# Plain float32 in place of split products for attention and the last graph product

### Which function is being tuned?

```python
# x (32, 256, 512), adj (256, 256); all float32
x = layernorm(x + L0(x))     # z_l, z_g, v = x W; two Gram graphs, masked; (K v) W_O
for wq, wk, bm in (L1, L2):  # graph attention over the 512 features
    q = einsum('c,bcn->bn', wq, x);  k = einsum('c,bcn->bn', wk, x)
    s = q[:, None, :] + k[:, :, None]
    att = softmax(where(s > 0, s, 0.01 * s), axis=-1)
    agg = einsum('bcn,bmn->bcm', x, att)
    x = layernorm(x + relu(einsum('oc,bcm->bom', adj, agg) + bm[None, :, None]))
x = layernorm(x + einsum('bnf,nm->bmf', x, adj) + bias)
```

### What was edited?

Attention (the graph product y, the product u) and the last graph product are no longer split. Their operands are used as float32, with one plain float32 matmul (two passes of TensorE in the profile, as the denominators have before) in place of three. The high and low copies of x, y, the attention tiles and the adjacency go, with their stages on ScalarE, VectorE and GpSimd. The sum of the attention tiles on GpSimd goes too: each of the four tiles is multiplied with ones on TensorE, into one accumulator. ScalarE copies y out of its accumulator, and the query and key columns are read from that copy. The layers write x1 and x2 in turn. TensorE's list of stages is as before, the others lose stages. The first layer's projections, Gram products and value products stay split.

```diff
-        aq_h, aq_l = sb("aq_h", [P, NT, AQ], F32R), sb("aq_l", [P, NT, AQ], F32R)
-        a2_h, a2_l = sb("a2_h", [P, NT, N], F32R), sb("a2_l", [P, NT, N], F32R)
+        aq, a2 = sb("aq", [P, NT, AQ]), sb("a2", [P, NT, N])
...
-        y_h = [sb("y_h", [P, 2, KD, YW], F32R), wg_y_h]
-        y_l = [sb("y_l", [P, 2, KD, YW], F32R), wg_y_l]
-        qk = sb("qk", [P, PAIRS, 2, KD, 2])
+        y_out = [sb("y_out", [P, 2, KD, YW]), sb("y_out_late", [P, 2, KD, YW], over="wg_h")]
...
-                for j in range(NT):
-                    if layer == 0:
-                        pe.wait_ge(x_lo[0][j].sem, x_lo[0][j].after(pair, (("KVN", "KVL")[j], h)))
-                        if first(pair):
-                            pe.wait_ge(consts_dve.sem, consts_dve.after(0, ("SM", 1)))
-                    else:
-                        pe.wait_ge(x_lo[1][j].sem, x_lo[1][j].after(pair, (("NRM", "LOW")[j], 0, h)))
+                wait_normed(pair, layer, h)
                 m = slice(0, YW) if layer == 0 else slice(2, 2 + YW)
                 for i in (0, 1) if which == "YA" else (2, 3):
                     b = yb[i % 2]
                     take(b, pair, (which, layer, h))
-                    c = slice(i * P, (i + 1) * P)
-                    split_product(b.t[:, 0:YW], [(x_h[pair][:, NT * h + t, c], x_l[pair][:, NT * h + t, c], aq_h[:, t, m], aq_l[:, t, m])
-                                                 for t in range(NT)], True, True).then_inc(b.full, 1)
+                    for t in range(NT):
+                        mm = pe.matmul(b.t[:, 0:YW], x_of(pair, layer)[:, NT * h + t, i * P:(i + 1) * P], aq[:, t, m],
+                                       start=t == 0, stop=t == NT - 1)
+                    mm.then_inc(b.full, 1)
...
-            def product(pair, layer, h, ot, i):
-                n, m = att_set(pair, h), y_cols(layer, ot)
-                return split_product(u_banks(pair, h)[ot].t[:],
-                                     [(y_h[pair][:, h, i, m], y_l[pair][:, h, i, m], att_h[n][:, i, :], att_l[n][:, i, :])],
-                                     i == 0, i == KD - 1)
-
             def apply(pair, layer, h, c):
-                if c == 0:
-                    for i in (0, 1):
-                        low, stage = ((att_lo_0, "AL"), (att_lo_1, "AN"))[i]
-                        pe.wait_ge(low.sem, low.after(pair, (stage, layer, h)))
-                        for ot in range(NT):
-                            if i == 0:
-                                take(u_banks(pair, h)[ot], pair, ("U", layer, h, 1))
-                            product(pair, layer, h, ot, i)
-                else:
-                    pe.wait_ge(att_lo_2.sem, att_lo_2.after(pair, ("AM", layer, h)))
-                    for ot in range(NT):
-                        for i in (2, 3):
-                            if (ot, i) == (0, 3):
-                                pe.wait_ge(att_lo_3.sem, att_lo_3.after(pair, ("AP", layer, h)))
-                            mm = product(pair, layer, h, ot, i)
-                        mm.then_inc(u_banks(pair, h)[ot].full, 1)
+                n = att_set(pair, h)
+                for i in (2 * c, 2 * c + 1):
+                    pe.wait_ge(att_val.sem, att_val.after(pair, ("AV", layer, h, c), i % 2 + 1))
+                    for ot, b in enumerate(u_banks(pair, h)):
+                        if i == 0:
+                            take(b, pair, ("U", layer, h, 1))
+                        mm = pe.matmul(b.t[:], y_out[pair][:, h, i, y_cols(layer, ot)], att[n][:, i, :],
+                                       start=i == 0, stop=i == KD - 1)
+                        if i == KD - 1:
+                            mm.then_inc(b.full, 1)
 
             def den(pair, layer, h):
 
                 take(yb[0], pair, ("DEN", layer, h))
-                pe.wait_ge(summed.sem, summed.after(pair, ("DS", layer, h)))
                 n = att_set(pair, h)
-                pe.matmul(yb[0].t[:], f32(ones[:]), den_sum[n][:], start=True, stop=True).then_inc(yb[0].full, 1)
+                for i in range(KD):
+                    pe.wait_ge(att_val.sem, att_val.after(pair, ("AV", layer, h, i // 2), i % 2 + 1))
+                    mm = pe.matmul(yb[0].t[:], f32(ones[:]), att[n][:, i, :], start=i == 0, stop=i == KD - 1)
+                mm.then_inc(yb[0].full, 1)
...
+                wait_normed(pair, 2, h)
                 for mt, b in enumerate(u_banks(pair, h)):
-                    c = slice(mt * P, (mt + 1) * P)
-                    split_product(b.t[:], [(a2_h[:, t, c], a2_l[:, t, c], x_h[pair][:, NT * h + t, :], x_l[pair][:, NT * h + t, :])
-                                           for t in range(NT)], False, True).then_inc(b.full, 1)
+                    for t in range(NT):
+                        mm = pe.matmul(b.t[:], a2[:, t, mt * P:(mt + 1) * P], x_after(pair, 1)[:, NT * h + t, :],
+                                       start=False, stop=t == NT - 1)
+                    mm.then_inc(b.full, 1)
...
-            def x_split(s, pair, stat_key, key, h, src):
-                act.wait_ge(rstd_known[s].sem, rstd_known[s].after(pair, stat_key))
-                normalise_1(s, pair, stat_key, h, src)
-                for j in range(NT):
-                    done = (normed, normed_1)[j][s]
-                    act.wait_ge(done.sem, done.after(pair, key))
-                    nc.scalar.activation(x_h[pair][:, NT * h + j, :], src[:, NT * h + j, :], ACT.Copy).then_inc(x_hi[s].sem, 1)
-
             def kvn(pair, h):
-                x_split(0, pair, ("KV", h), ("KVN", h), h, x1[pair])
+                act.wait_ge(rstd_known[0].sem, rstd_known[0].after(pair, ("KV", h)))
+                normalise_1(0, pair, ("KV", h), h, x1[pair])
 
             def y(pair, layer, h, which):
                 for i in (0, 1) if which == "YA" else (2, 3):
                     b = yb[i % 2]
                     act.wait_ge(b.full, b.filled(pair, (which, layer, h)))
...
-                    nc.scalar.activation(qk[:, pair, h, i, :], b.t[:, q_cols(layer)], ACT.Copy).then_inc(qk_cols.sem, 1)
-
                     if i == 0 and layer == 1:
                         act.wait_ge(u_banks(pair, h)[1].full, u_banks(pair, h)[1].filled(pair, ("U", 0, h, 1)))
-                    nc.scalar.activation(y_h[pair][:, h, i, :], b.t[:, 0:YW], ACT.Copy).then_inc(y_hi.sem, 1)
+                    nc.scalar.activation(y_out[pair][:, h, i, :], b.t[:, 0:YW], ACT.Copy).then_inc(b.free, 1)
...
-            def att_split(pair, layer, h, c):
-                n = att_set(pair, h)
-
-                last = before(pair, layer, h)
-                if last and c == 0:
-                    used = u_banks(last[0], last[2])[1]
-                    act.wait_ge(used.full, used.filled(last[0], ("U",) + last[1:] + (1,)))
-                for i in (2 * c, 2 * c + 1):
-                    act.wait_ge(att_val.sem, att_val.after(pair, ("AV", layer, h, c), i % 2 + 1))
-                    nc.scalar.activation(att_h[n][:, i, :], att[n][:, i, :], ACT.Copy).then_inc(att_hi.sem, 1)
...
-            def low(s, pair, key, h, src):
-                dve.wait_ge(x_hi[s].sem, x_hi[s].after(pair, key, 2))
-                t = NT * h + 1
-                nc.vector.tensor_tensor(x_l[pair][:, t, :], src[:, t, :], f32(x_h[pair][:, t, :]), sub).then_inc(x_lo[s][1].sem, 1)
...
-            def y(pair, layer, h, which):
-                if which == "YB":
-
-                    for part in ("YA", "YB"):
-                        dve.wait_ge(qk_cols.sem, qk_cols.after(pair, (part, layer, h)))
-                    nc.vector.reduce_max(q_most[:, pair, h, :], qk[:, pair, h, :, 0], AX_X).then_inc(q_top.sem, 1)
-                for i in (0, 1) if which == "YA" else (2, 3):
-                    b = yb[i % 2]
-                    dve.wait_ge(y_hi.sem, y_hi.after(pair, (which, layer, h), i % 2 + 1))
-                    nc.vector.tensor_tensor(y_l[pair][:, h, i, :], b.t[:, 0:YW], f32(y_h[pair][:, h, i, :]), sub).then_inc(b.free, 1)
+            def q_most_of(pair, layer, h):
+
+                for b in yb:
+                    dve.wait_ge(b.free, b.read(pair, ("YB", layer, h)))
+                nc.vector.reduce_max(q_most[:, pair, h, :], y_out[pair][:, h, :, q_at(layer)], AX_X).then_inc(q_top.sem, 1)
...
-            def low_tile(pair, layer, h, i):
-                n, c = att_set(pair, h), i // 2
-                dve.wait_ge(att_hi.sem, att_hi.after(pair, ("AH", layer, h, c), i % 2 + 1))
-                return nc.vector.tensor_tensor(att_l[n][:, i, :], att[n][:, i, :], f32(att_h[n][:, i, :]), sub)
-
-            def att_low_0(pair, layer, h):
-                low_tile(pair, layer, h, 0).then_inc(att_lo_0.sem, 1)
...
-            def sums(pair, layer, h):
-                n = att_set(pair, h)
-
-                last = before(pair, layer, h)
-                if last:
-                    pool.wait_ge(yb[0].full, yb[0].filled(last[0], ("DEN",) + last[1:]))
```

(163 more changed lines are left out.)

54 lines of the change are left out of this document (10 added, 44 removed).

### What did one profiled run look like?

The page is one execution under the profiler, slowest core; times in us unless marked ns, Lnnn a source line. Parts: engine busy times, 40 slices in busy tenths (PEclk is TensorE's granted clock), DMA queues, the critical chain, the costliest instruction groups (busy, mean ns, idle before and its releaser), DMA issues.

```text
span 280.8 us, 3717 instructions; the slowest of 8 cores (274.5 to 280.8 us)
## 1 busy us (share of the span) xinstructions
PE 234.5 (84%) x1256; PEld 195.7 (70%) x1256; DVE 205.6 (73%) x448; ACT 143.5 (51%) x342; POOL 116.4 (41%) x88
## 2 busy tenths in 40 slices
PE   1999499999999999998897689679857589969870
PEld 1788398899998899987676467547636458637640
DVE  1485942206827865779689959998995988999994
ACT  4464602123454059566269558449358355338442
POOL 2470000005332125117924388697821929493210
PEclk9999979999999999999799869799997659988995
DMA  6999200003000000002200000000000000000108
GB/s 163 252 294 258 91 0 0 2 0 77 2 0 2 0 2 0 4 0 47 103 0 4 0 0 2 2 0 0 0 0 0 4 0 1 0 2 35 39 19 205
DMA packets 6468, 11.32 MB, mean 40 GB/s; under 512 B 1201, under 2 KB 1841, under 8 KB 6450
## 3 DMA queue, kind: packets, MB, share of 16 engines
q1 hardware_dynamic: 6450, 11.09, 14.3%
HBM read 8.99 MB, written 2.10 MB: 39 GB/s over the span
## 4 chain that ended last, share of the span: by engine, by line
PE 39%; DVE 39%; issue 8%; SPq 5%; ACT 4%; DMA 3%; DVEq 0%; ACTq 0%
PE bank_p L467 18%; PE bank_g L467 11%; DVE att L1092 5%; PE bank_y L467 4%; DMA u<-in_adjq 3%; DVE stats L1120 3%; DVE x L1117 3%; DVE x_late L1117 2%; PE bank_u L467 2%; DVE u L1109 2%; DVE stats L1143 2%; DVE att_l L1098 2%; DVE x_l L1026 2%; SPq L423 2%; DVE qs L1078 2%
## 5 line engine op out<-in xcount | busy, mean ns | idle before, releaser
L1208 POOL TENSOR_TENSOR xt_l<-xt_in,xt_h 128x512 fp32r<-128x512 f32 x6 | 7.7, 1284 | 50.2 <-ACT xt_h L740 50.2
L790 ACT ACTIVATE log_var<-mean_var,eps_col 128x2 f32<-128x2 f32 x16 | 4.7, 294 | 41.5 <-DVE mean_var L1124 18.3
L1092 DVE TENSOR_SCALAR att<-k_exp,ab 128x512 f32<-128x512 f32 x32 | 22.3, 753 | 3.4 <-ACT k_exp L845 3.1
L467 PE MATMUL bank_g<-z_h 128*128 128x256 f32 x64 | 19.1, 298 | 3.6 <-DVE wv_l L919 3.6
L1199 POOL TENSOR_TENSOR z_l<-z_whole,z_h 128x512 fp32r<-128x512 f32 x8 | 10.3, 1293 | 27.5 <-ACT z_whole L763 27.5
L1172 POOL TENSOR_TENSOR den_sum<-att 128x512 f32<-128x512 f32 x8 | 12.2, 1519 | 22.6 <-DVE att L1092 22.6
L467 PE MATMUL bank_g<-z_h,z_l 128*128 128x256 f32 x64 | 18.8, 294 | 0.0
L467 PE MATMUL bank_g<-z_l,z_h 128*128 128x256 f32 x64 | 18.8, 293 | 0.0
L467 PE MATMUL bank_p<-xt_h,wg_y_h 128*128 128x256 f32 x64 | 18.1, 282 | 0.0
L467 PE MATMUL bank_p<-xt_l,wg_y_h 128*128 128x256 f32 x64 | 18.0, 281 | 0.0
L467 PE MATMUL bank_p<-xt_h,wg_y_l 128*128 128x256 f32 x64 | 17.9, 280 | 0.0
(11 more groups left out here) (252 smaller groups left out, 876.2 us busy)
## 6 DMA issues: line engine op xcount, KB each, us to landing
xt_in<-in_xt SPq DMA_DIRECT2D x6, 256.0 KB, 4.4
att<-in_w_l SPq DMA_DIRECT2D x4, 256.0 KB, 6.6
x<-in_w_o SPq DMA_DIRECT2D x4, 256.0 KB, 7.3
x<-in_w_v SPq DMA_DIRECT2D x4, 256.0 KB, 7.5
wg_stage<-in_w_g SPq DMA_DIRECT2D x4, 256.0 KB, 8.7
x<-in_xn SPq DMA_DIRECT2D x2, 512.0 KB, 8.5
x_late<-in_xn SPq DMA_DIRECT2D x2, 512.0 KB, 5.0
out<-x SPq DMA_DIRECT2D x4, 256.0 KB, 3.1
```

Of the source, the lines that this page charges most:

```text
L467: last = pe.matmul(outap, a, b, start=start and m == 0, stop=stop and m == n - 1)
L1092: nc.vector.tensor_scalar(att[n][:, i, :], k_exp[n][:], ab[:, pair, h, 0, i:i + 1], ab[:, pair, h, 1, i:i + 1], mult, vmax).then_inc(att_v ...
L1208: nc.gpsimd.tensor_tensor(xt_l[:, c, :], xt_stage(pair, c), f32(xt_h[:, c, :]), ALU.subtract).then_inc(xt_lo.sem, 1)
```

### What were the times without the change?

| what | value |
|---|---|
| median of 2 runs | 281.51 us (280.96 to 282.06) |
| the profiled execution, its own time | 282.58 us |
| its span (core 5, the slowest) | 280.8 us |
| spans of the 8 cores | 274.5 to 280.8 us |
| TensorE matmul busy | 234.5 us (84%) |
| VectorE busy | 205.6 us (73%) |
| ScalarE busy | 143.5 us (51%) |
| GpSimd busy | 116.4 us (41%) |
| chain that ended last | TensorE 39%, VectorE 39%, issue 8% |

### What did the forecast say?

VectorE was taken to bound the late part before, TensorE after: 120 us, 149 us of late TensorE work and a 7.7 us tail give 277 us, plus 5 to 8 us of waits and low clock: 283.5 us, range 276 to 292.

### Did it help?

The edit saved 1.0% of the run time.

The changed kernel takes 278.46 us (median of 17 runs) against 281.81 us before (median of 16 runs on the same chips). The ratio is 0.990, with a 95% interval of 0.987 to 0.992: faster by about 1%, beyond the noise, where 283.5 us and so a slightly slower kernel was forecast. (One run of the 17, at 312.16 us with a low clock on one die, is left out of the ratio.) The profiled execution took 277.42 us, its span is 275.6 us on core 7.

The account below looks back on a forecast made before the run.

Parts of the forecast that it names:

- what bounded the kernel before, and that the limit moves to TensorE: Behind 120 us VectorE set the order; it falls to about 85 to 100 us and TensorE becomes the limit.
- the added TensorE work: Over the kernel, dearer float32 products and more denominator products add about 38 us on TensorE.
- the three terms given: On TensorE: attention and last-graph products add 12.8 us, graph products 5.1 us, 24 more denominator products 20.9 us.
- The way to a larger gain that was named: Streamed plain float32 matmuls have a shorter pitch, 0.8 us: 8 us off, ending near 275 us.
- the base of TensorE's late work: From 120 us, TensorE's 124.8 us at clock 0.89 is about 111 us at full clock, 149 us with 38 us added.
- The forecast's sum without waits: 120 us, then 149 us of late TensorE work and the 7.7 us tail, ending at 277 us without a stall.
- the waits: Query and key columns passing through four engines, and some low clock, cost 5 to 8 us.
- the tail: VectorE, ScalarE and store behind the last product, 7.7 us as in the kernel before.

### Why the time fell by 1% where slightly slower was forecast

**The main cause of the outcome.** The change trades VectorE and GpSimd work, which set the pace of the late part, for TensorE work, which then sets it, and the two nearly cancel. TensorE gets 38 us more in all, 37 us of them in the late part (from 120 us). There its idle time falls from 36 to 11.5 us, and what it loses to a low clock falls from about 15 us to almost nothing. The 15 us are worked out so: 144.1 us of busy time after, less the 37 us added, are 107 us; the core read before was 2.8 us late, so it had 110 us of work left behind 120 us, and took 124.8 us for it.

The parts of the change were measured alone. Plain float32 products with the sum still on GpSimd took 260.3 us, against 280.2 us of the kernel before on the same chip (7.0% faster). The four denominator matmuls of each stage in the otherwise unchanged kernel before took 279.1 us (ratio 0.997, 0.994 to 1.000, so next to no change). Both together are 1.0% faster, which on that chip is 277.3 us. So plain float32 gives the gain, and the denominators take back 17 us of it, since they are put on a TensorE that hardly waits any more.

**Right: what bounded the kernel before, and that the limit moves to TensorE.** The forecast said that VectorE and the splits set the late part, not TensorE. With the low parts of attention and the last graph product left out and TensorE's matmuls unchanged in number, the kernel took 248.7 us against 280.2 us (ratio 0.886): some 32 us of the time before were the low parts' doing. The matmuls needed 109.9 us of busy time in the late part instead of 124.8 us, which also fits the 110 us of work above. Whether VectorE's subtractions or GpSimd's weigh more was not tried apart.

**Right: the added TensorE work.** It was forecast as 38 us (the three terms given, 12.8, 5.1 and 20.9 us, add up to 38.8). Measured: 80 products of 512 columns at 0.858 instead of 0.698 us, 12.8 us; 64 of 258 columns at 0.435 instead of 0.363 us, 4.6 us; 24 more denominator products at 0.858 us, 20.6 us; 38.0 us. The product was priced at 0.87 us from one pair of passes of a denominator in the trace before. That nearly all of this work shows in the time was measured as well: with the attention product alone as three float32r matmuls (without its low parts) the changed kernel took 267.5 us, 9.8 us less than 277.3 us, where the prices give 10.2 us; with the denominators taken off TensorE it took 17.0 of 20.6 us less. The way to a larger gain that was named, a product of 0.8 us in a long row of them, was not what happened.

**Wrong: the base of TensorE's late work, and with it the direction.** The forecast took 124.8 us of busy time by the mean clock of 0.89, 111 us, and 38 us more, so 149 us; measured were 144.1 us, 4.9 us less. This is the largest miss. The forecast's sum without waits was 277 us; with 4.9 us less and its own 6.5 us of waits it would have given 278.6 us, a small gain. About 0.9 us of the miss is added work that lies ahead of 120 us (12 of the 64 graph products, at 0.072 us more each), and 1.3 us is the product of busy time and mean clock, 111 us where the two traces together give 109.8 us. About 2.8 us is a late start of the one core that was read. In the execution before, core 5, the slowest, reached the value products at 118.55 us, and core 7 at 115.77 us. First core 5, then core 7, in the chain (start us, us, what):

```profile
118.55 5.61 PE bank_p L467 x24
```

```profile
115.77 5.61 PE bank_p L467 x24
```

Core 5 had lost this time near the start: TensorE was busy 16.4 of the 20 us from 20 to 40 us there, and all 20 on core 7. Core 6 was late too, at 117.79 us, and the other five cores stood between 115.29 and 115.97 us. The changed kernel reaches the same matmuls at 115.75 us on its slowest core, and between 114.10 and 115.90 us on all. The sum had taken the 2.8 us of core 5 for work of the late part. They need not be chance alone: in the kernel before without the low parts of the late products the slowest core was late as well, at 117.30 us. On core 5 the chain runs from the landing of the adjacency at 24.6 us through ScalarE's and VectorE's splits, those of the adjacency among them, to TensorE at 35.0 us, and the change takes the splits of the adjacency away. That they cause the delay was not tried.

**Wrong, by less: the waits.** To the sum of 277 us the forecast added 5 to 8 us, for the query and key columns that pass through four engines and for some low clock. Measured were 4.8 us of waits on TensorE, and a granted clock of 1.00 up to its last matmul. This miss alone did not turn the direction: 277 and 4.8 us are 281.8 us, still no gain over the median of 281.5 us. In the trace TensorE's list puts 3.4 us products between the steps of these chains, and VectorE and ScalarE have time to spare. Where TensorE is to be busy nearly throughout, the low clock has to go out of the sum with its waits: the granted clock was 0.89 with 36 us idle and 0.99 with 11.5 us idle. The Trainium skill, page "TensorE: Matmul & The Clock Gate", section "HAM oscillation — how this bites in real kernels", states that gaps in the matmul work bring the low clock back; by that rule, the trace agrees.

**A little wrong: the tail.** Taken over from before as 7.7 us; measured 6.7 us (268.95 to 275.6 us). VectorE now had one addition and its statistics to do behind the last matmul, not two, for it had caught up. In the kernel before, the last matmul had ended at 272.1 us, 8.7 us before the end of the span, and the 7.7 us count from the first of the two additions, which VectorE reached late.

These three misses make 4.9 us, 1.7 us (the middle of 5 to 8, less 4.8) and 1.0 us, 7.6 us in all: 283.5 less 7.6 is 275.9 us, and the span measured is 275.6 us. The forecast had also set the span equal to the time, which lies 1.8 us above it in this execution (277.4 us); that miss goes the other way. That 278.6 us, the sum with the base put right alone, lies so near the measured median of 278.5 us is luck: the misses of the waits and the tail, 2.7 us, and this one of 1.8 us largely cancel.

**How the gain spreads over the cores.** The slowest core's span fell by 5.2 us, from 280.8 to 275.6 us, but the spread of the cores fell from 6.3 us (274.5 to 280.8) to 1.7 us (273.9 to 275.6). Before, the clock of the cores was 0.929 to 0.968; after it is 0.992 to 0.997 on all. Idle time summed up does not settle the clock of a core: before, from 120 us to the end of its span, core 7 was idle for 38 us at a granted clock of 0.94, core 5 for 36 us at 0.89. Core 7, which had the best clock before, did not gain in these two executions; cores 5 and 6 gained over 5 us each, and they are the two that had started late. Before:

```profile
core 5: 280.8 us, clock 0.929
core 6: 280.2 us, clock 0.935
core 7: 274.5 us, clock 0.968
```

and after the change:

```profile
core 5: 275.6 us, clock 0.996
core 6: 274.7 us, clock 0.996
core 7: 275.6 us, clock 0.997
```

How much of the late idle time was the waits by themselves and how much was the low clock beside them was not tried apart; from kernel to kernel the two went together.

### What carries over to other kernels?

When a change takes work from the engines that make TensorE wait and gives TensorE more, count TensorE's stream at full clock, add the tail, and compare the sum with the time before; in the kernels here the low clock went with the waits, so only waits that the new order really keeps should be added. Once TensorE is busy throughout, extra matmuls count nearly in full: a reduction that GpSimd can do in its idle time is cheaper there (here by 17 us) than as extra matmuls, although the same exchange changed next to nothing (ratio 0.997) while TensorE waited. Read the base from more than one core, for a late start of the slowest one is easily taken for work of the late part.

### What was not expected of the hardware?

A plain float32 product of 512 columns costs 0.858 us in two records of the profile, 1.23 times the 0.698 us of three float32r matmuls, and 3.7 times one of them (0.233 us). The Trainium skill, page "FP8 and Floating Point Precision", section "TensorE Precision Notes", states four passes through the array for true float32; four times 0.233 us would be an estimate of 0.93 us, by that page, and the trace has 0.858 us, so the measured price agrees roughly and is a little lower.

VectorE's operations were up to 2.5 times as long while GpSimd worked. The residual addition took 739 to 746 ns in every instance of the changed kernel, where GpSimd stands still by then, and 734 to 1840 ns in the kernel before, with a median of 1778 ns in one group; two of them took 3.51 us together at 174.2 us, while GpSimd did three subtractions in 4.64 us. With only the sums back on GpSimd, one group of it stood at 1246 ns and the attention tiles at 749 ns on average, against 541 ns. The Trainium skill, page "SBUF — State Buffer", section "Who interferes with whom", states that a VectorE instruction with two inputs in SBUF contends with a GpSimd one that reads SBUF, and calls the port pair that they share an exclusive lock. The residual addition has two such inputs. By that rule the trace agrees: 1778 ns is 744 ns and 1.0 us more, which fits a wait for part of a GpSimd operation of 1.3 to 1.8 us. So GpSimd's 82 us of late work also cost VectorE time that no row of GpSimd shows.
